# Bias of a graph convolution added by GpSimd after the convolution's own addition, with one scaling moved to the next stage

**Profile.** The page is one execution under the profiler, slowest core; times in us unless marked ns, Lnnn a source line. Parts: engine busy times, 40 slices in busy tenths (PEclk is TensorE's granted clock), DMA queues, the critical chain, the costliest instruction groups (busy, mean ns, idle before and its releaser), DMA issues.

```text
span 789.8 us, 12282 instructions
## 1 busy us (share of the span) xinstructions
PE 770.3 (98%) x3617; PEld 637.0 (81%) x3617; DVE 613.0 (78%) x1558; ACT 476.8 (60%) x993; POOL 212.9 (27%) x265
## 2 busy tenths in 40 slices
PE   9999999999999999999999999999999999999995
PEld 8888888878788787878878787887878788787874
DVE  4846788797878879687887968778797887879666
ACT  4775674747567474756747475674747567474352
POOL 0000140513314051331504133150413315042533
PEclk9999999999999999999999999999999999999998
DMA  8225055370635537064453606455260644526002
GB/s 293 54 48 154 27 120 161 76 199 10 183 92 119 160 67 206 6 173 105 115 164 61 190 28 173 106 116 163 55 198 26 166 113 110 169 50 208 23 0 109
DMA packets 97539, 90.74 MB, mean 115 GB/s; under 512 B 6128, under 2 KB 69872, under 8 KB 97520
## 3 DMA queue, kind: packets, MB, share of 16 engines
q1 hardware_dynamic: 97232, 89.97, 42.3%
q10 hardware_dynamic: 288, 0.52, 0.2%
HBM read 57.93 MB, written 32.54 MB: 115 GB/s over the span
## 4 chain that ended last, share of the span: by engine, by line
PE 54%; DVE 21%; ACT 18%; issue 5%; POOL 1%; DVEq 0%; POOLq 0%
PE ring L304 17%; PE ring L376 11%; PE gram L304 7%; PE ring L378 5%; ACT x_in L613 4%; PE gram L376 4%; PE gram L378 4%; DVE kernels L941 3%; ACT q_sb L649 3%; DVE v_lo L815 3%; DVE x_in L846 3%; ACT v_hi L585 2%; DVE c_degc_g L945 2%; DVE turns L840 2%; PE gram L336 2%
## 5 line engine op out<-in xcount | busy, mean ns | idle before, releaser
L304 PE MATMUL gram<-turns 128*128 128x512 f32 x512 | 164.4, 392 | 0.0
L585 ACT ACTIVATE turns<-ring 128x512 fp32r<-128x512 f32 x102 | 60.9, 598 | 121.5 <-PE ring L378 113.5
L304 PEld LDWEIGHTS gram<-turns 128*128 128x128 f32 x512 | 96.2, 188 | 19.4
L304 PE MATMUL ring<-w_vo_hi,turns 128*128 128x512 f32 x256 | 101.3, 396 | 0.0
L304 PE MATMUL ring<-w_vo_half,turns 128*128 128x512 f32 x256 | 99.8, 390 | 0.0
L304 PE MATMUL ring<-w_vo_lo,turns 128*128 128x512 f32 x256 | 99.7, 390 | 0.0
L304 PE MATMUL gram<-y_low,turns 128*128 128x512 f32 x256 | 99.7, 390 | 0.0
L1228 POOL TENSOR_SCALAR c_less_mean<-c_sum_x 128x4 f32<-128x4 f32 x15 | 3.6, 240 | 349.0 <-ACT x_in L622 326.2
L1241 POOL TENSOR_TENSOR x<-x,bias_b 128x512 f32<-128x512 f32 x60 | 80.7, 1375 | 4.0 <-DVE c_fac_l L909 4.0
L815 DVE TENSOR_TENSOR y_low<-ring,turns 128x512 fp32r<-128x512 f32 x102 | 69.0, 683 | 14.2 <-ACT turns L585 14.2
L815 DVE TENSOR_TENSOR v_lo<-ring,v_hi 128x512 fp32r<-128x512 f32 x64 | 43.9, 687 | 30.5 <-ACT v_hi L585 30.5
(11 more groups left out here) (216 smaller groups left out, 1804.4 us busy)
## 6 DMA issues: line engine op xcount, KB each, us to landing
x_in<-in_x SPq DMA_DIRECT2D x68, 256.0 KB, 4.6
spilled<-x_in SPq DMA_DIRECT2D x60, 256.0 KB, 4.6
turns<-spilled SPq DMA_DIRECT2D x60, 256.0 KB, 4.3
x<-in_x SPq DMA_DIRECT2D x60, 256.0 KB, 5.6
out<-x SPq DMA_DIRECT2D x58, 256.0 KB, 2.1
squares<-row_of SPq DMA_DIRECT2D x15, 256.0 KB, 3.1
kernels<-in_w_lang_t SPq DMA_DIRECT2D x2, 512.0 KB, 4.3
x<-in_w_grav_t SPq DMA_DIRECT2D x2, 512.0 KB, 6.7
```

Of the source, the lines that this page charges most:

```text
L304: mm = pe.matmul(dst, lhs(a, t), rhs(b, t), start=(t == 0 and (a, b) == passes[0]), stop=(t == terms - 1 and (a, b) == passes[-1]))
L585: act.activation(dst, src, ACT.Copy).then_inc(S[done], 1)
```

**Timings so far.**

- median of 3 runs: 792.1 us (791.41 to 792.39)
- the profiled execution: time, span: 791.72 us, 789.8 us
- TensorE (PE) busy: 770.3 us, 98%
- VectorE (DVE) busy: 613.0 us, 78%
- ScalarE (ACT) busy: 476.8 us, 60%
- GpSimd (POOL) busy: 212.9 us, 27%
- bias add on GpSimd (L1241), 60 of them: 80.7 us, 1375 ns each
- TensorE waiting for the v_lo split on VectorE: 8.1 us in 14 waits

**Task.**

```python
h = relu(layernorm(x))
z_l, z_g, v = h @ W_lang.T, h @ W_grav.T, h @ W_V.T
A_l = max(cos(z_l, z_l), 0) * not_eye          # cosine kernel
A_g = exp(-dist2(z_g, z_g) / (2 sigma^2)) * not_eye   # Gaussian kernel
K = w_l * rows_to_one(A_l * adj) + (1 - w_l) * rows_to_one(A_g * adj)
x = x + (K @ v) @ W_O.T
h = relu(layernorm(x))
out = x + (adj * adj).T @ h + bias             # the convolution and its bias
```

**Change tried.** VectorE's `finish` no longer waits for the bias. It adds the convolution and counts `convolved`, which also frees the ring bank; GpSimd waits for that, adds the bias chunk by chunk and counts `out_ready`, for which the store waits. GpSimd's turn for a pair still ends with `add_bias`. On ScalarE the scaling of batch 0's Gaussian kernel goes from behind the second V split to behind the first Y split of the next pair. The pair before the last keeps the former order, in functions of its own.

```diff
@@ ScalarE
             def kernel_and_y(p, par):
                 q = p - 1
-                split_y(p, par, L, (0, 1))
+                split_y(p, par, L, (0,))
+                scale_g(q, 0)
+                split_y(p, par, L, (1,))
                 scale_g(q, 1)
...
                 split_hi(p, "mm_v", "v_lo", v[0], "v_hi", (1,))
-                scale_g(p, 0)
                 halve(p + 1, 1 - par, (0, 1))
@@ VectorE
             def finish(q, cs=range(C)):
                 for c in cs:
-                    after(dve, "x1_bias", C, q, c + 1)
                     after(dve, "mm_l", C, q, c + 1)
-                    convolved = CONVOLVE_BEFORE[c][0] if isinstance(q, int) and q == LAST - 1 else ring_bank("out_ready", c)
-                    dve.tensor_tensor(x1[:, c, :], x1[:, c, :], convolved, ALU.add).then_inc(S["out_ready"], 1)
+                    dve.tensor_tensor(x1[:, c, :], x1[:, c, :], ring_bank("convolved", c), ALU.add).then_inc(S["convolved"], 1)
+
+            def finish_before(c):
+                after(dve, "x1_bias", C, 0, c + 1)
+                after(dve, "mm_l", C, LAST - 1, c + 1)
+                dve.tensor_tensor(x1[:, c, :], x1[:, c, :], CONVOLVE_BEFORE[c][0], ALU.add).then_inc(S["out_ready"], 1)
@@ GpSimd
-            def add_bias(q, cs=range(C)):
-                x1 = x1_of(q)
+            def add_bias(q):
+
+                for c in range(C):
+                    after(pool, "convolved", C, q + 1, c + 1)
+                    pool.tensor_tensor(x1[:, c, :], x1[:, c, :], bias_b[:], ALU.add).then_inc(S["out_ready"], 1)
+
+            def add_bias_before(cs):
                 for c in cs:
-                    after(pool, "h1_lo", C, q, c + 1)
+                    after(pool, "h1_lo", C, LAST - 1, c + 1)
                     pool.tensor_tensor(x1[:, c, :], x1[:, c, :], bias_b[:], ALU.add).then_inc(S["x1_bias"], 1)
```

More of the change, by code:

```diff
@@ L55, in adjacency_block @@
         PLACES = [(name, j) for name in ("yl_lo", "yg_lo", "x1_ready", "v_lo") for j in range(4)]
-        PLACES += [("out_ready", j) for j in range(4)]
+        PLACES += [("convolved", j) for j in range(4)]
         Y_SPARE = {("yl_lo", 3): (gram[1][1], ("y_dist", C, -1, C)),
@@ L141, in adjacency_block @@
             col_l col_g kg_scaled k_ready mm_kt kT_hi kT_lo
-            mm_o x1_ready stat1 var1 rstd1 norm1 h1_f h1_hi h1_lo x1_bias mm_l out_ready
+            mm_o x1_ready stat1 var1 rstd1 norm1 h1_f h1_hi h1_lo x1_bias mm_l convolved out_ready
             kl_scaled h1_f_pool h1_f_dve x_biased out_staged late_out last_out""".split()
@@ L458, in convolve @@
                 else:
-                    dst = bank("out_ready", j, p)
+                    dst = bank("convolved", j, p)
                 after(pe, "h1_lo", C, p - 1, NC * (b + 1))
@@ L1055, in _ @@
             dve.tensor_copy(ones_r[:], ones[:]).then_inc(S["c_ones"], 1)
+            dve.sem_inc(S["convolved"], C)
             dve.sem_inc(S["out_ready"], C)
@@ L1196, in last_pair @@
                 split_h1(LAST, (0,))
-                finish(before, (0,))
+                finish_before(0)
                 shift(LAST, mv1, rs1, nm1, "rstd1", "norm1", (2, 3), 1)
@@ L1202, in last_pair @@
                     finish_last(c)
-                finish(before, (1,))
+                finish_before(1)
             pairs(dve, one_pair, last_pair)
@@ L1297, in add_staged @@
                 after(pool, "h1_lo", C, LAST, C)
-                after(pool, "x1_bias", C, LAST - 1, c + 1)
+                after(pool, "x1_bias", C, 0, c + 1)
                 pool.tensor_tensor(x1[:, c, :], x1[:, c, :], h[:, c, :], ALU.add).then_inc(S["late_out"], 1)
@@ L1306, in last_pair @@
                 inverse_norms_last(0)
-                add_bias(before, (0, 1))
+                add_bias_before((0, 1))
                 inverse_norms_last(1)
                 after(pool, "col_l", 4, LAST, 4)
-                add_bias(before, (2, 3))
+                add_bias_before((2, 3))
                 rstd(LAST, mv1, ve1, rs1, "var1", "rstd1", (0, 1), half=0)
```

**Predicted.** The prediction took the kernel to be bound by TensorE, busy 98% of the span. Minus 12 us for the vanished convolution wait plus 14 us of new wait at the Y splits gave 793.5 us, range 781 to 799.

**Effect.** Slower: a run takes 0.62% more time than it did.

The changed kernel takes 796.92 us (796.54 to 797.52), the kernel before 792.15 us beside it on the same chip: the ratio is 1.0062, with a 95% interval of 1.0045 to 1.0080. It is slower by about 5 us, inside the predicted range.

The account below looks back on a forecast made before the run.

Parts of the forecast that it names:

- TensorE's wait at the convolution vanishes and brings 12 us: Third convolution product waits for the last v_lo split's ring bank; about 0.85 us lost per pair over 14 pairs should vanish.
- That wait is there because the bias adds hold up the Gaussian sums on VectorE: Beside GpSimd's adds, VectorE's masked Gaussian sum takes 1.50 us instead of 0.41, the clamp 1.13, making the v_lo split late.
- Two or three cosine sums wait for an add, and VectorE is 2.1 us later: Moved adds, 1.35 us each, meet the four 0.42 us cosine sums; VectorE reaches the Y splits about 2.1 us later.
- About 1.0 us of new wait per pair remains, 14 us in all: TensorE's new wait at the Y splits, after 1.2 us to spare absorbs part of VectorE's 2.1 us delay.
- The spare time of 1.2 us: Gap between the second Y split's end at 358.24 us and TensorE taking its bank at 359.47 us.
- TensorE's slow restart: At the convolution, TensorE's 0.58 us wait plus the slow restart was counted as about 0.85 us lost per pair.
- Loads and stores have room enough: Claimed that loads and stores have room enough under the change; no time was added for them.
- The strongest way to the other side, that the spare time swallows the hold-up: Cosine sums held up by 1.2 us or less, kernel ends at 780 to 782 us; chance of faster 0.38.
- The sum: Whole kernel: minus 12 us at the convolution plus 14 us at the Y splits, giving 793.5 us.

**Why the prediction came out in its range, and which step was off.**

The main cause of the slower time: GpSimd's four bias adds of a pair, 5.42 us together, now run while VectorE makes the four sums of the cosine kernel, which read two tiles from SBUF each, and a sum waits until the running add has ended. Two of the four sums take 1.50 us instead of 0.42, the splits of the Y products behind them come about 2.25 us later, and TensorE waits for the ring banks that they free. With the adds cut to four columns, and nothing else changed, the kernel took 779.03 us against 796.92. By the ratios to the kernel before (0.9842 and 1.0062) the adds in their new place cost about 17.4 us.

Point by point:

- *TensorE's wait at the convolution vanishes and brings 12 us.* It vanished, 0.88 us in a pair or 12.3 us in 14. The kernel with the adds cut short ran at 0.9842 of the kernel before, 12.5 us less.
- *That wait is there because the bias adds hold up the Gaussian sums on VectorE.* This was the origin but not the whole path. With the scaling of the Gaussian kernel moved alone, and the bias where it was, the sums stayed held up (1.50 us) and the kernel took 782.6 us, 9 us less than before. The delay reached TensorE through ScalarE, whose queue stood still for 2.21 us until the scaling had its factor. Taking the scaling out of that queue was enough for most of the gain, 0.65 of the 0.88 us in a pair. With the bias moved alone the wait vanished too, but the kernel took 795.79 us: the move of the bias added less than it took back.
- *Two or three cosine sums wait for an add, and VectorE is 2.1 us later.* Two waited, and the second Y split came 2.24 to 2.26 us later.
- *About 1.0 us of new wait per pair remains, 14 us in all.* This term was too small, and here the prediction's step failed. The cost was about 17.4 us: 1.41 us in every other pair and 1.05 us in the others. The 2.1 us of delay were 2.25. The spare time of 1.2 us was read from the chain of waits; by TensorE's own rows in the kernel before it was 1.06 us in that pair and 1.43 us in the pair ahead of it. And TensorE's slow restart, which the prediction counts at the convolution, is not named here: from the product that waits for the second split to the first attention product TensorE takes 5.82 us (361.40 to 367.22), before 5.66 (359.30 to 364.96). In the longer pairs that product starts 1.25 us later than before, counted from the first product of Y (8.29 us, before 7.04), and 0.16 us of slow restart make it 1.41. That the others came to 1.05 us, next to the forecast of 1.0, is luck: more spare time than assumed made up for the longer delay and the restart. The two lengths come from VectorE's loop over two pairs, which ends between the cosine factors and the first Y split and idles there for 0.29 us. In the kernel before that idle time lay in the spare time of the split and could not be seen in the pairs' lengths, all 46.2 us; once the held-up sums had used the spare time up, it counted. With VectorE's loop written out the kernel's ratio to the kernel before was 1.0024 against 1.0062, 3.0 us less, and its pairs took about 46.4 us each. The rest of the cost, 17.4 less 3.0, is 14.4 us.
- *Loads and stores have room enough.* With the store released ahead of the adds, and the adds kept but made on a tile no longer needed, the kernel took 795.84 us; the later store costs nothing that shows.
- *The strongest way to the other side, that the spare time swallows the hold-up,* would have needed a delay within the spare time of 1.06 to 1.43 us. It was 2.25 us.
- *The sum.* 792.1 less 12 plus 14 is 794.1 us; the prediction wrote 793.5. The two terms nearly cancel, and the range of 18 us had room for a term that was 3 us too small.

The Trainium skill, page "SBUF — State Buffer", section "Who interferes with whom", states that a VectorE instruction with two SBUF inputs contends with a GpSimd instruction that reads SBUF, and that the port pair behind this is an exclusive lock. The trace agrees for the bias adds: a sum went from 0.42 to 1.50 us. With the adds started only behind the cosine factors, where the kernel took 808.17 us, the sums were free, but two doublings of the rests went together from 1.28 to 2.80 us and two mixings from 0.87 to 2.33 us. All of these have two SBUF inputs, while the splits, with one input in PSUM, kept 0.68 us.

What stays open: which instructions with one SBUF tile an add holds up. In the kernel before, the clamp and the factor of the Gaussian sums took 1.13 and 1.01 us beside an add, against 0.17 and 0.23 us without one, while the reciprocal between them kept its 0.17 us. No run here varied them.

**What to carry to other kernels.**

Before moving work to GpSimd or within it, list what VectorE runs beside it in the new place: here the instructions that read two tiles from SBUF waited for the end of the running GpSimd add, and so did two small ones that read one; the splits, with one input in PSUM, did not. When two edits come together, run each alone: here one brought 9 us and the other, which looked like its partner, had a cost that outweighed it. Spare time ahead of a wait hides other delays too, such as a loop's end; whoever uses the spare time up pays for those as well.

**What the hardware showed that was not expected.**

The hold-up goes both ways. In the kernel after, GpSimd's affine step of h1, four instructions that read one tile with two columns of scalars, runs beside a VectorE instruction with two SBUF inputs. The second and third of GpSimd's four, then VectorE's:

```profile
378.29 0.78 POOL L210 TENSOR_SCALAR h<-x,c_rs,c_nm 128x512 f32<-128x512 f32 x1
...
379.05 1.22 POOL L210 TENSOR_SCALAR h<-x,c_rs,c_nm 128x512 f32<-128x512 f32 x1
```

```profile
378.92 0.69 DVE L987 SCALAR_TENSOR_TENSOR h1s_lo<-h,h1s_hi 128x512 fp32r<-128x512 f32 x1
381.30 0.69 DVE L987 SCALAR_TENSOR_TENSOR h1s_lo<-h,h1s_hi 128x512 fp32r<-128x512 f32 x1
```

The VectorE instruction takes 0.69 us at 378.92, and the same at 381.30 when the step has ended. The GpSimd instruction that starts 0.13 us behind it takes 1.22 us, where the other three take 0.78: this time GpSimd waits. The page "SBUF — State Buffer" of the Trainium skill, section "Who interferes with whom", states that the order of issue, and not the shape of the operation, decides which of the two blocks; these rows agree. The bias adds show it too: those that start behind a cosine sum take 1.49 to 1.50 us, the first ones 1.29 to 1.30 us.

The second thing was the price of a loop's end on VectorE: about 0.36 us in a pair (46.40 against 46.76 us), paid only once nothing hid it.
